# Two mixture-of-experts stages of a fused kernel: the POOL program written out and its indices converted at once, the router as stationary operand, eight places for gathered and for result rows

## The chip, the cores and the metric

One core of a Trainium2 chip runs the whole program; the other cores are idle. The metric is the device time of one execution in microseconds. PE is TensorE, DVE is VectorE, ACT is ScalarE, POOL is GpSimd, SP is SyncE; the last issues most of the plain DMAs.

## What is computed

The program is a two-layer network on 8 x 1024 tokens of 128 features, all in fp32. Six parts follow each other, each added to the residual `x`:

```
x = x + 0.5 * L0_ffn(layernorm(x))     # 8 small experts, top 2, and a shared one
x = x + L0_attn(layernorm(x))          # a selective scan, then gated chunked attention
x = x + 0.5 * L0_ffn(layernorm(x))
x = x + 0.5 * L1_ffn(layernorm(x))     # the changed stage, first time  (ffn_c)
x = x + L1_attn(layernorm(x))
x = x + 0.5 * L1_ffn(layernorm(x))     # the changed stage, second time (ffn_d)
```

The changed stage is `L1_ffn`: each token goes to the one expert of eight with the highest router logit.

```
logits = xf @ router_w + router_b                      # [8192, 8]
top1   = argmax(logits)
h      = gelu(xf @ W1[e] + b1[e], approximate=False)   # 128 -> 512
y      = h @ W2[e] + b2[e]                             # 512 -> 128, e = top1 of the token
```

## The kernel before

`stage_expert_ffn` (from line 1329) does this in four blocks of engine programs. Within a block each engine has a program of its own, written by hand, and the engines meet at semaphores; the order on an engine is the order of the code. The tokens stay in SBUF as `X`, 64 tiles of 128.

**Front** (lines 1382 to 1424, 1492 to 1499, 1514 to 1541). 16 blocks of 512 tokens. DVE normalises a block in two instructions (lines 125 and 127) into one of four places of `xn`; SP stores it to DRAM as `normalised_rows`; PE turns its four tiles into PSUM (`turn_block`, line 1523); ACT copies them to `xtp` (line 1499); PE multiplies each turned tile, as stationary operand, with the router, 8 moving columns (`route_logits`, line 1530); DVE adds the bias and keeps the logits as `lg` (line 1409). PE's order is: turn block i + 1, then the router products of block i.

**Routing** (lines 1426 to 1488, 1500 to 1511, 1542 to 1555). From the logits DVE, PE, ACT and POOL work out a sorted order of the tokens by expert, in 72 tiles of 128 places of which 71 can hold work. It leaves three tables: `expert` (the expert of each tile), `gather_row` and `scatter_row` (for each place the row to read and to write), the latter two in fp32.

**Tile loop** (lines 1558 to 1684). For each of 71 tiles:
- POOL gathers 128 rows of `normalised_rows` into one of R = 4 places of `xg` by an indirect DMA (line 1586). It first waits for `idx_ready`, with a semaphore instruction that counts up `gate` between the wait and the DMA.
- PE turns the tile (`turn`, line 1660), ACT copies it to `xt` (line 1638).
- DVE copies the expert's weights to `w1e` and `w2e` (lines 1618 and 1622), each with two places.
- PE makes the hidden values in four matmuls, each of two fp32 passes (line 1668), ACT applies the gelu (line 1645), PE multiplies with `w2e` (`downs`, line 1678).
- DVE converts the tile's column of `scatter_row` to integers in `s_idx` (line 1611), adds the bias into one of four places of `yt` (line 1612), and converts the gather indices of the tile four ahead to `g_idx` (line 1624), after the tile's place in `xg` is free.
- POOL scatters the 128 result rows to `expert_rows` (line 1591).

All four engines run this in a loop of four tiles a turn (`tiles`, and `pool.Fori` at line 1595), with tiles written out ahead of it. POOL's order is four gathers, then gather m + 4 and scatter m in turn.

**Residual** (lines 1687 to 1716): the rows come back by plain DMAs and DVE adds them to `X`. In the second run the result is stored as well.

Lines outside the stage that the prediction speaks of: 274 (products on POOL in the first feed-forward stage, four a block, with a `gate` count ahead of each block), 450 and 451 (its fp32 matmuls of 512 columns), 852 to 864 (projections of the scan, contractions over 128, 8 and 1 rows), 1321 (plain DMAs of POOL that load the experts' weights), 2137 (the second attention's products with 64 columns of weights).

Of the kernel before, what the change touches and what calls it, by code (L numbers as in the profile page):

```python
# [1328 lines left out]
def stage_expert_ffn(k, name, w, weights, n_dram, y_dram, out=None):  # L1329
# [17 lines left out]
    R = 4  # L1347
    n_rows = n_dram.rearrange("(t p) f -> p t f", p=P)
    y_rows = y_dram.rearrange("(t p) f -> p t f", p=P)
    with ExitStack() as ctx:  # L1350
# [3 lines left out]
        gather_row, scatter_row = sb("gather_row", [P, ROWS + R]), sb("scatter_row", [P, ROWS])  # L1354
        expert = sb("expert", [P, ROWS], I32)
        ps = k.ps
        with ExitStack() as part:
# [3 lines left out]
            xn, xtp = psb("xn", [P, NB, TB, D]), psb("xtp", [P, 2, BLOCK])  # L1361
            em8, lg, tmp, cum, oh = (psb(n, [P, T, E]) for n in ("em8", "lg", "tmp", "cum", "oh"))
# [5 lines left out]
            past = psb("past", [P, ROWS, E])  # L1368
            OG, OR = 8, 2
# [3 lines left out]
            (router_in, w_in, var_ready, std_ready, dve_step, xn_scaled, xn_ready, turned, xtp_ready, lg_done, lg_kept, oh_ready, ranks,  # L1373
             rows_ready, lanes_ready, laned, tiled, inverted, gate) = k.sems(
                part, name, "router_in w_in var_ready std_ready dve_step xn_scaled xn_ready turned xtp_ready lg_done lg_kept oh_ready ranks "
# [6 lines left out]
            with nc.Block() as block:  # L1382
# [15 lines left out]
                def _(dve):  # L1398
# [6 lines left out]
                    step(dve.memset(gather_row[:, ROWS:], 0.0))  # L1405

                    def keep_logits(i, u):
                        dve.wait_ge(lg_done, i + 3)
                        dve.tensor_tensor(lg[:, bass.ds(i * TB, TB), :], ps[:, 2 + u, 0:TB * E].rearrange("p (t e) -> p t e", e=E),
                                          rb[:].rearrange("p (a e) -> p a e", a=1).broadcast_to([P, TB, E]), ALU.add).then_inc(lg_kept, 1)  # L1410
# [5 lines left out]
                    with dve.Fori(0, NBLK // NB - 1) as turn:  # L1416
                        for b in range(NB):
                            i = turn * NB + b
                            dve.wait_ge(turned, i + 3)
                            dve.wait_ge(n_stored[b], turn * 16 + 16)  # L1420
                            normalise_block(k, dve, xn[:, b, :, :], i + NB, xn_scaled, xn_ready, i + NB)
                            keep_logits(i, b % 2)
                    for b in range(NB):
                        keep_logits(NBLK - NB + b, b % 2)

# [61 lines left out]
                    step(dve.scalar_tensor_tensor(out=scatter_row[:], in0=scatter_row[:], scalar=-1.0, in1=gather_row[:, 0:ROWS], op0=ALU.add, op1=ALU.add))  # L1487
                    step(dve.tensor_scalar(gather_row[:, 0:ROWS], gather_row[:, 0:ROWS], -1.0, 0.0, ALU.add, ALU.max))

                @block.scalar  # L1490
                def _(act):
                    ln_scale_act(k, act, var_ready, std_ready)
                    act.sem_inc(xtp_ready, 2)
                    with act.Fori(0, NBLK // 2) as half:
                        for u in range(2):
                            i = half * 2 + u
                            act.wait_ge(turned, i + 3)
                            act.wait_ge(lg_done, i + 1)
                            act.activation(xtp[:, u, :], ps[:, u, :], ACT.Copy).then_inc(xtp_ready, 1)
# [14 lines left out]
                def _(pe):  # L1514
                    pe.sem_inc(turned, 2)
                    pe.sem_inc(lg_done, 2)
                    pe.wait_ge(router_in, 16)

                    def turn_block(i, b):
                        pe.wait_ge(xn_ready, i + 1)  # L1520
                        pe.wait_ge(xtp_ready, i + 1)
                        for c in range(TB):
                            last = pe.transpose(ps[:, b % 2, c * P:(c + 1) * P], xn[:, b, c, :], k.ident[:])
# [9 lines left out]
                    turn_block(0, 0)  # L1533
                    with pe.Fori(0, NBLK // NB - 1) as turn:
                        for b in range(NB):
                            turn_block(turn * NB + b + 1, (b + 1) % NB)
                            route_logits(turn * NB + b, b % 2)
                    for b in range(NB - 1):
                        turn_block(NBLK - NB + b + 1, b + 1)
                        route_logits(NBLK - NB + b, b % 2)  # L1540
                    route_logits(NBLK - 1, (NB - 1) % 2)
# [16 lines left out]
        xg, xt = sb("xg", [P, R, D]), sb("xt", [P, 2, P])  # L1558
        w1e, w2e = sb("w1e", [P, 2, W1N]), sb("w2e", [P, 2, W2N])
        hid, yt = sb("hid", [P, 2, F]), sb("yt", [P, R, D])  # L1560
        g_idx, s_idx = sb("g_idx", [P, R], mybir.dt.uint32), sb("s_idx", [P, R], mybir.dt.uint32)
        (idx_ready, turned, xt_ready, w1_ready, w2_ready, up, gelu, down, y_ready, gate) = k.sems(
            ctx, name + "b", "idx_ready turned xt_ready w1_ready w2_ready up gelu down y_ready gate")
        gathered = k.sems(ctx, name + "b", " ".join(f"gathered{r}" for r in range(R)))
# [731 lines left out]
```

## Time and profile before

| | |
|---|---|
| median of 3 runs | 2264.67 us (2263.73 to 2266.45) |
| the profiled execution, its own time | 2267.13 us |
| its span (first to last instruction) | 2265.1 us |
| PE busy | 1792.9 us (79%) |
| DVE busy | 1427.8 us (63%) |
| POOL busy | 969.4 us (43%) |
| ACT busy | 963.5 us (43%) |
| front of the changed stage | 1273.8 to 1316.0, and 1951.5 to 1993.4 |
| its tile loop | 1358.0 to 1557.0, and 2035.6 to 2235.0 |

The whole program is a sequence of stages with different limits, so the shares of the span say little about one of them; the two stages in question are read by themselves. The busy time of PE overstates its work, since matmuls are pipelined and their ends are modelled: what counts there is the distance from one start to the next.

### The profile page before, as it was taken

To read this page: it belongs to the slowest core of one execution; us is meant where nothing else is said; L and a number is where in the kernel's file an instruction comes from. 1 tells how busy PE (TensorE), PEld (TensorE's weight loads), DVE (VectorE), ACT (ScalarE), POOL (GpSimd) and SP (SyncE) were. 2 spreads that over 40 slices of the span, in tenths; PEclk is the share of its full clock that TensorE was granted. 3 is DMA by queue.
4 is the path that set the end of the run, shared out by engine and by line. 5 is a ranking of instruction groups with operands and counts; after the bars stand their busy time and mean duration, and the time that the engine had idled before them with its cause. 6 is when DMAs were issued, how large, how long until landed. Compare 5 with 4: busy or idle time off the path is not lost. (4 is left out here: it accounts for less than half of the span.)

```text
span 2265.1 us, 33254 instructions
## 1 busy us (share of the span) xinstructions
PE 1792.9 (79%) x8608; PEld 1165.1 (51%) x8608; DVE 1427.8 (63%) x3030; ACT 963.5 (43%) x2116; POOL 969.4 (43%) x714
## 2 busy tenths in 40 slices
PE   4999957888887668869999848883659999838883
PEld 3666623333333235546666737773526566737772
DVE  5555369999999937775554574555754545674553
ACT  2333265565655337753332115552434334315551
POOL 0433338888888622113333027773011110037772
PEclk9999959999999989988999759997769999759997
DMA  3422224444434400015333201113000000201115
GB/s 103 105 63 68 60 92 141 138 140 138 132 131 149 139 16 1 0 38 141 76 76 76 70 13 45 50 49 96 17 1 1 1 0 0 74 11 47 50 49 168
DMA packets 106946, 156.54 MB, mean 69 GB/s; under 512 B 20108, under 2 KB 65256, under 8 KB 106872
## 3 DMA queue, kind: packets, MB, share of 16 engines
q1 hardware_dynamic: 87672, 127.90, 19.9%
q0 software_dynamic: 10608, 23.50, 3.8%
q10 hardware_dynamic: 8592, 4.26, 0.6%
q8 instruction: 34, 0.56, 0.1%
q14 instruction: 40, 0.33, 0.1%
HBM read 132.67 MB, written 22.94 MB: 69 GB/s over the span
## 5 line engine op out<-in xcount | busy, mean ns | idle before, releaser
L829 POOL TENSOR_TENSOR scan_dec<-scan_dec,scan_c_all 128x1024 f32<-128x1024 f32 x128 | 300.9, 2359 | 92.2 <-DVE scan_dec L687 92.2
L687 DVE TENSOR_TENSOR_SCAN scan_dec<-scan_dec,ps 128x1024 f32<-128x1024 f32 x128 | 292.8, 2287 | 13.2
L890 PE MATMUL ps<-scan_dec,ident 128*128 128x512 f32 x512 | 253.5, 623 | 1.1 <-ACT Y L785 1.1
L680 DVE TENSOR_TENSOR ps<-scan_dtu,ps 128x1024 f32<-128x1024 f32 x128 | 157.4, 1230 | 24.6 <-PE ps L877 11.4
L781 ACT ACTIVATE scan_dec<-scan_dt,scan_a_neg 128x1024 f32<-128x1024 f32 x128 | 144.8, 1143 | 52.5 <-PE ps L890 41.8
L877 PE MATMUL ps<-scan_bc,scan_sel 128*128 128x512 bf16 x256 | 83.5, 410 | 102.7 <-DVE ps L680 100.1
L274 POOL TENSOR_TENSOR ffn_a_hid<-ffn_a_prod,ffn_a_coef 128x512 f32<-128x512 f32 x64 | 82.5, 1304 | 186.8 <-DMA ffn_a_coef<-expert_rows 101.8
L1993 POOL TENSOR_TENSOR attn_tp<-attn_powers,attn_feats 128x1280 f32 x14 | 32.6, 2331 | 285.9 <-PE ps L2129 285.9
L890 PEld LDWEIGHTS ps<-scan_dec,ident 128*128 128x128 f32 x512 | 101.2, 199 | 94.9 <-issue 72.6
L274 POOL TENSOR_TENSOR ffn_b_hid<-ffn_b_prod,ffn_b_coef 128x512 f32<-128x512 f32 x64 | 82.6, 1308 | 149.9 <-DVE ffn_b_prod L343 85.3
L397 ACT ACTIVATE ffn_b_silu<-ps 128x512 f32<-128x512 f32 x80 | 47.8, 597 | 155.4 <-PE ps L451 155.4
L397 ACT ACTIVATE ffn_a_silu<-ps 128x512 f32<-128x512 f32 x80 | 47.8, 597 | 152.2 <-PE ps L451 152.2
L877 PEld LDWEIGHTS ps<-scan_bc,scan_sel 128*128 128x128 bf16 x256 | 17.9, 99 | 182.3 <-DVE ps L680 176.4
L1645 ACT ACTIVATE ffn_d_hid<-ps,ffn_d_w1e 128x128 f32<-128x128 f32 x284 | 88.5, 370 | 40.7 <-PE ps L1668 40.5
L1645 ACT ACTIVATE ffn_c_hid<-ps,ffn_c_w1e 128x128 f32<-128x128 f32 x284 | 88.5, 370 | 39.5 <-PE ps L1668 39.5
L2068 ACT ACTIVATE attn_lg<-attn_lg,attn_top 128x128 f32<-128x128 f32 (+3 forms) x64 | 49.5, 774 | 109.9 <-DVE attn_top L2020 109.7
L352 DVE SCALAR_TENSOR_TENSOR X<-ps,X 128x512 f32 (+1 forms) x32 | 22.1, 691 | 102.6 <-PE ps L465 102.6
L450 PE MATMUL ps<-ffn_b_xt,ffn_b_wg 128*128 128x512 f32 (+1 forms) x160 | 85.2, 614 | 0.7 <-DVE ffn_b_prod L343 0.7
L450 PE MATMUL ps<-ffn_a_xt,ffn_a_wg 128*128 128x512 f32 (+1 forms) x160 | 84.3, 609 | 0.7 <-DVE ffn_a_prod L343 0.7
L1591 POOL DMA_INDIRECT expert_rows<-ffn_d_yt,ffn_d_s_idx x71 | 71.7, 1009 | 30.0 <-issue 20.2
L1591 POOL DMA_INDIRECT expert_rows<-ffn_c_yt,ffn_c_s_idx x71 | 71.3, 1004 | 30.6 <-issue 18.9
L1586 POOL DMA_INDIRECT ffn_c_xg<-normalised_rows,ffn_c_g_idx x72 | 73.1, 1016 | 26.2 <-issue 18.6
(463 smaller groups left out, 4439.1 us busy)
## 6 DMA issues: line engine op xcount, KB each, us to landing
scan_c_all<-normalised_rows SPq DMA_DIRECT2D x128, 512.0 KB, 3.7
ffn_a_coef<-expert_rows SPq DMA_DIRECT2D x32, 512.0 KB, 7.9
ffn_b_coef<-expert_rows SPq DMA_DIRECT2D x32, 512.0 KB, 7.9
normalised_rows<-ffn_c_xn SPq DMA_DIRECT2D x16, 256.0 KB, 2.3
ffn_c_y_in<-expert_rows SPq DMA_DIRECT2D x16, 256.0 KB, 2.9
normalised_rows<-ffn_d_xn SPq DMA_DIRECT2D x16, 256.0 KB, 2.3
ffn_d_y_in<-expert_rows SPq DMA_DIRECT2D x16, 256.0 KB, 5.2
out_x<-X ACTq DMA_DIRECT2D x16, 256.0 KB, 5.5
```

Of the source, the lines that this page charges most:

```text
L274: pool.tensor_tensor(hid[:, u, j, :], prod[:, u, j, :], coef[:, c, j, :], ALU.mult).then_inc(scaled, 1)
L397: act.activation(silu[:, (u + j) % 2, :], ps[:, (u + j) % 2, :], ACT.Silu).then_inc(siluq, 1)
L450: pe.matmul(ps[:, b, :], wg[:, j * P:(j + 1) * P], x_in, start=True, stop=True)
L680: dve.tensor_tensor(two(2), dtu[:, u, :], two(0), ALU.mult).then_inc(inc_done, 1)
L687: dve.tensor_tensor_scan(out=dec[:, n % RS, :], data0=dec[:, n % RS, :], data1=two(2), initial=0.0, op0=ALU.mult, op1=ALU.add).then_inc(sc ...
L781: act.activation(dec[:, n % RS, :], dt[:, u, :], ACT.Exp, scale=a_neg[:, n:n + 1]).then_inc(dec_ready, 1)
L829: pool.tensor_tensor(dec[:, n % RS, :], dec[:, n % RS, :], c_all[:, n % CB, :], ALU.mult).then_inc(out_done, 1)
L877: last = pe.matmul(ps[:, h, :], sel[:, n, :], bc[:, u, h * BLOCK:(h + 1) * BLOCK], start=True, stop=True)
L890: last = pe.matmul(ps[:, 4 + h, :], k.ident[:], dec[:, n % RS, h * BLOCK:(h + 1) * BLOCK], start=n == 0, stop=n == N - 1)
L1586: pool.indirect_dma_start(xg[:, r, :], None, n_dram[:, :], bass.IndirectOffsetOnAxis(g_idx[:, r:r + 1], 0)).then_inc(gathered[r], 16)
L1591: pool.indirect_dma_start(y_dram[:, :], bass.IndirectOffsetOnAxis(s_idx[:, r:r + 1], 0), yt[:, r, :], None).then_inc(scattered[r], 16)
L1645: act.activation(hid[:, s, c * P:(c + 1) * P], hidden(c, s), ACT.Gelu, bias=w1e[:, s, F + c:F + c + 1]).then_inc(gelu, 1)
```

## The change

Three things change in `stage_expert_ffn`; the residual part keeps its four places.

1. **Front.** The router (8 columns) is now the stationary operand and the turned block of 512 tokens the moving one: one matmul a block, whose result stands as 8 rows of 512. ACT copies these rows to SBUF (`lgt`), and PE turns them back in four transposes of [8, 128] (`turn_logits`), one block later. The loops of the front are written out.
2. **Indices.** The two last instructions of the routing write `g_idx` and `s_idx` for all 72 tiles as integers. The casts in the loop are gone.
3. **POOL's program** is written out tile by tile, waits directly on `turned` and `y_ready` with constants, and has no `gate` count. `xg` and `yt` have eight places. Eight gathers come first; then gather m + 8 and scatter m - 2 in turn. DVE, ACT and PE loop over eight tiles a turn.

```diff
-    R = 4
+    RG, RY = 8, 8
...
-        gather_row, scatter_row = sb("gather_row", [P, ROWS + R]), sb("scatter_row", [P, ROWS])
+        g_idx, s_idx = sb("g_idx", [P, ROWS], mybir.dt.uint32), sb("s_idx", [P, ROWS], mybir.dt.uint32)
...
+            lgt = psb("lgt", [E, 2, BLOCK])
...
-                    step(dve.memset(gather_row[:, ROWS:], 0.0))
...
-                    step(dve.scalar_tensor_tensor(out=scatter_row[:], in0=scatter_row[:], scalar=-1.0, in1=gather_row[:, 0:ROWS], op0=ALU.add, op1=ALU.add))
-                    step(dve.tensor_scalar(gather_row[:, 0:ROWS], gather_row[:, 0:ROWS], -1.0, 0.0, ALU.add, ALU.max))
+                    step(dve.tensor_scalar(g_idx[:], gather_row[:], -1.0, 0.0, ALU.add, ALU.max))
+                    step(dve.scalar_tensor_tensor(out=s_idx[:], in0=scatter_row[:], scalar=-1.0, in1=gather_row[:], op0=ALU.add, op1=ALU.add))
...
+                    def keep_router(i):
+                        act.wait_ge(lgt_done, i + 1 + 2)
+                        act.wait_ge(lg_done, i + 1)
+                        act.activation(lgt[:, i % 2, :], ps[0:E, 2 + i % 2, :], ACT.Copy).then_inc(lgt_ready, 1)
+
+                    for i in range(NBLK):
+                        act.wait_ge(turned, i + 3)
+                        act.wait_ge(lgt_done, i + 1)
+                        act.activation(xtp[:, i % 2, :], ps[:, i % 2, :], ACT.Copy).then_inc(xtp_ready, 1)
+                        if i > 0:
+                            keep_router(i - 1)
+                    keep_router(NBLK - 1)
...
-                    def route_logits(i, u):
+                    def route_logits(i):
                         pe.wait_ge(xtp_ready, i + 3)
+                        pe.wait_ge(lgt_ready, i + 1)
+                        pe.matmul(ps[0:E, 2 + i % 2, :], router[:], xtp[:, i % 2, :], start=True, stop=True).then_inc(lgt_done, 1)
+
+                    def turn_logits(i):
+                        pe.wait_ge(lgt_ready, i + 3)
                         pe.wait_ge(lg_kept, i + 1)
                         for c in range(TB):
-                            last = pe.matmul(ps[:, 2 + u, c * E:(c + 1) * E], xtp[:, u, c * P:(c + 1) * P], router[:], start=True, stop=True)
+                            last = pe.transpose(ps[:, 4 + i % 2, c * E:(c + 1) * E], lgt[:, i % 2, c * P:(c + 1) * P], k.ident[0:E, 0:E])
                         last.then_inc(lg_done, 1)
...
+                    turn_block(0)
+                    for i in range(NBLK):
+                        if i + 1 < NBLK:
+                            turn_block(i + 1)
+                        route_logits(i)
+                        if i > 0:
+                            turn_logits(i - 1)
+                    turn_logits(NBLK - 1)
...
-                def gather(m, r):
-                    pool.wait_ge(idx_ready, m + 1)
-                    pool.sem_inc(gate, 1)
-                    pool.indirect_dma_start(xg[:, r, :], None, n_dram[:, :], bass.IndirectOffsetOnAxis(g_idx[:, r:r + 1], 0)).then_inc(gathered[r], 16)
+                def gather(m):
+                    if m >= RG:
+                        pool.wait_ge(turned, m - RG + 1)
+                    pool.indirect_dma_start(xg[:, m % RG, :], None, n_dram[:, :], bass.IndirectOffsetOnAxis(g_idx[:, m:m + 1], 0)).then_inc(gathered[m % RG], 16)
...
-                for m in range(R):
-                    gather(m, m)
-                with pool.Fori(0, (ROWS - R) // R) as turn:
-                    for r in range(R):
-                        gather(turn * R + (R + r), r)
-                        scatter(turn * R + r, r)
-                for m in range(ROWS - R, WORK):
-                    scatter(m, m % R)
+                for m in range(RG):
+                    gather(m)
+                for m in range(WORK + 2):
+                    if m + RG < ROWS:
+                        gather(m + RG)
+                    if m >= 2:
+                        scatter(m - 2)
...
                 def finish(m, r, s, q):
                     dve.wait_ge(down, m + 3)
-                    if not (isinstance(q, int) and q == 0):
-                        dve.wait_ge(scattered[r], q * 16)
-                    dve.tensor_copy(s_idx[:, r:r + 1], scatter_row[:, bass.ds(m, 1)])
-                    dve.tensor_tensor(yt[:, r, :], ps[:, 4 + s, 0:D], w2e[:, s, NF * D:], ALU.add).then_inc(y_ready, 1)
+                    used = q * (RG // RY) + r // RY
+                    if not (isinstance(used, int) and used == 0):
+                        dve.wait_ge(scattered[r % RY], used * 16)
+                    dve.tensor_tensor(yt[:, r % RY, :], ps[:, 4 + s, 0:D], w2e[:, s, NF * D:], ALU.add).then_inc(y_ready, 1)
...
-                    dve.wait_ge(turned, m + 1)
-                    dve.tensor_copy(g_idx[:, r:r + 1], gather_row[:, bass.ds(m + R, 1)]).then_inc(idx_ready, 1)
```

On PE, in the front of the first of the two stages, before (`xn` is the normalised block, `ident` the identity, `xtp` the turned block; a row with "x4" stands for four instructions in a row):

```order
L1523 MATMUL ps<-ident,ffn_c_xn 128x128 x4
L1527 REGISTER_ALU
L1530 MATMUL ps<-ffn_c_router,ffn_c_xtp 128x8 x4
L1523 MATMUL ps<-ident,ffn_c_xn 128x128 x4
L1527 REGISTER_ALU
L1530 MATMUL ps<-ffn_c_router,ffn_c_xtp 128x8 x4
```

And the same place in the changed program:

```order
L1530 MATMUL ps<-ident,ffn_c_xn 128x128 x8
L1536 MATMUL ps<-ffn_c_xtp,ffn_c_router 8x512
L1530 MATMUL ps<-ident,ffn_c_xn 128x128 x4
L1536 MATMUL ps<-ffn_c_xtp,ffn_c_router 8x512
L1542 MATMUL ps<-ident,ffn_c_lgt 128x8 x4
L1530 MATMUL ps<-ident,ffn_c_xn 128x128 x4
L1536 MATMUL ps<-ffn_c_xtp,ffn_c_router 8x512
L1542 MATMUL ps<-ident,ffn_c_lgt 128x8 x4
```

Four router products a block became one, with four transposes of the logits behind it, a block later.

On POOL, at the start of the tile loop, before:

```order
L1586 DMA ffn_c_xg<-normalised_rows,ffn_c_g_idx 128x128 x4
L1595 UNCONDITIONAL_BRANCH
L1595 ISA
L1586 DMA ffn_c_xg<-normalised_rows,ffn_c_g_idx 128x128
L1589 REGISTER_ALU
L1591 DMA expert_rows<-ffn_c_yt,ffn_c_s_idx 17408x128
L1584 REGISTER_ALU
L1586 DMA ffn_c_xg<-normalised_rows,ffn_c_g_idx 128x128
```

And in the changed program:

```order
L1596 DMA ffn_c_xg<-normalised_rows,ffn_c_g_idx 128x128 x11
L1600 DMA expert_rows<-ffn_c_yt,ffn_c_s_idx 17408x128
L1596 DMA ffn_c_xg<-normalised_rows,ffn_c_g_idx 128x128
L1600 DMA expert_rows<-ffn_c_yt,ffn_c_s_idx 17408x128
L1596 DMA ffn_c_xg<-normalised_rows,ffn_c_g_idx 128x128
```

The first scatter moved from behind the fifth gather to behind the eleventh, and nothing stands between the DMAs. The semaphore instructions that count up `gate`, one ahead of each DMA of before, are not among the rows of this view.

## Rows read from the trace of the kernel before

**Rows 1.** Busy time by stretch: us, busy (x instructions) by engine, PE clock, DMA share, GB/s

```profile
1273.80:1316.00 42.20, 39.76 (x192) 39.29 (x192) 24.73 (x51) 9.56 (x16) 0.00 (x0) 0.50 0.36 101
...
2035.60:2235.00 199.40, 166.73 (x1208) 144.80 (x1208) 99.11 (x355) 102.57 (x357) 144.67 (x143) 0.98 0.18 47
```

**Rows 2.** Timeline of PE in the front: start us, duration us, instruction

```profile
1277.87 1.71 PE L1530 MATMUL ps<-ffn_c_router,ffn_c_xtp 128*128 128x8 f32 x8
1279.43 1.09 PE L1523 MATMUL ps<-ident,ffn_c_xn 128*128 128x128 f32 x4
1280.32 1.71 PE L1530 MATMUL ps<-ffn_c_router,ffn_c_xtp 128*128 128x8 f32 x8
```

**Rows 3.** Line 1409: count, ns min/median/max, first and last start

```profile
L1409 DVE TENSOR_TENSOR ffn_c_lg<-ps,ffn_c_rb x16: 183/191/193, 1280.9 to 1315.7; 128x32 f32 x12, 128x32 f32<-128x32 f32 x4
```

**Rows 4.** Timeline of POOL in the loop: also idle before and releaser

```profile
1458.35 1.05 POOL L1586 DMA_INDIRECT ffn_c_xg<-normalised_rows,ffn_c_g_idx  x1 [0.30 <-issue]
```

**Rows 5.** Timeline of PE, start of the tile loop

```profile
1368.37 1.06 PE L1668 MATMUL ps<-ffn_c_xt,ffn_c_w1e 128*128 128x128 f32 x8
...
1370.35 0.82 PE L1668 MATMUL ps<-ffn_c_xt,ffn_c_w1e 128*128 128x128 f32 x5
```

**Rows 6.** Timeline of PE, start of the second small-expert stage

```profile
1030.06 1.91 PE L451 MATMUL ps<-ffn_b_xt,ffn_b_wu 128*128 128x512 f32 x2
1031.77 1.90 PE L450 MATMUL ps<-ffn_b_xt,ffn_b_wg 128*128 128x512 f32 x2
```

**Rows 7.** Timeline of PE's weight loads, first block of the front

```profile
1276.96 0.71 PEld L1523 LDWEIGHTS ps<-ident,ffn_c_xn 128*128 128x128 f32 x4 [0.60 <-DVE ffn_c_xn L127]
```

**Rows 8.** Timeline of PE's weight loads in the scan

```profile
297.01 0.50 PEld L856 LDWEIGHTS ps<-scan_raw,scan_dtw 8*128 8x128 f32 x2 [0.33 <-ACT scan_raw L731]
299.01 0.50 PEld L852 LDWEIGHTS ps<-scan_xn,scan_xpw 128*128 128x128 f32 x2 [1.50 <-issue]
```

**Rows 9.** Timeline of PE in the scan

```profile
303.78 2.08 PE L864 MATMUL ps<-scan_vw,scan_xn 128*128 128x128 f32 x8
305.79 2.07 PE L861 MATMUL ps<-scan_vb,scan_ones 1*128 1x512 f32 x2
```

**Rows 10.** Timeline of POOL, first scatter and end of the loop

```profile
1369.76 1.00 POOL L1591 DMA_INDIRECT expert_rows<-ffn_c_yt,ffn_c_s_idx  x1 [4.94 <-DVE ffn_c_g_idx L1624]
...
1552.91 0.97 POOL L1591 DMA_INDIRECT expert_rows<-ffn_c_yt,ffn_c_s_idx  x1 [1.41 <-DVE ffn_c_yt L1612]
1554.22 0.97 POOL L1591 DMA_INDIRECT expert_rows<-ffn_c_yt,ffn_c_s_idx  x1 [0.34 <-issue]
```

**Rows 11.** The page's costliest groups: count | busy us, mean ns | idle before

```profile
L1591 POOL DMA_INDIRECT expert_rows<-ffn_c_yt,ffn_c_s_idx x71 | 71.3, 1004 | 30.6 <-issue 18.9
L1586 POOL DMA_INDIRECT ffn_c_xg<-normalised_rows,ffn_c_g_idx x72 | 73.1, 1016 | 26.2 <-issue 18.6
```

**Rows 12.** Timeline, first instructions of the loop

```profile
1357.49 0.17 DVE L1626 CAST ffn_c_g_idx<-ffn_c_gather_row 128x4 uint32<-128x4 f32 x1 [0.54 <-PEq L1382]
1358.56 1.13 POOL L1586 DMA_INDIRECT ffn_c_xg<-normalised_rows,ffn_c_g_idx  x1 [4.54 <-DVE ffn_c_g_idx L1626]
...
1360.00 0.97 POOL L1586 DMA_INDIRECT ffn_c_xg<-normalised_rows,ffn_c_g_idx  x1 [0.30 <-issue]
```

**Rows 13.** POOL: plain DMAs (groups by line, 1010 to 1130), products (timeline)

```profile
L1321 POOL DMA_DIRECT2D expert_w<-in_L_ffn_W x8 | 6.1, 765 | 0.0
...
1047.77 9.86 POOL L274 TENSOR_TENSOR ffn_b_hid<-ffn_b_prod,ffn_b_coef 128x512 f32<-128x512 f32 x8 [21.78 <-DMA ffn_b_coef<-expert_rows]
```

**Rows 14.** Timeline of DVE, the result that the scatter at 1552.91 waits for

```profile
1551.84 0.28 DVE L1612 TENSOR_TENSOR ffn_c_yt<-ps,ffn_c_w2e 128x128 f32<-128x128 f32 x1
```

**Rows 15.** Second attention: timeline of PE, then busy time by stretch

```profile
1670.56 5.17 PE L2137 MATMUL ps<-attn_tpt,attn_wc 128*64 128x512 f32 x6 [0.87 <-DVE attn_tpt L2038]
...
1676.00:1680.00 4.00, 2.12 (x14) 1.42 (x15) 1.97 (x3) 0.36 (x1) 0.96 (x1) 1.00 0.00 0
```

**Rows 16.** Scan: busy time by stretch

```profile
300.00:310.00 10.00, 9.18 (x24) 4.56 (x22) 3.79 (x5) 8.62 (x15) 2.78 (x3) 0.50 0.55 186
```

More of the change, by code:

```diff
@@ L1415, in _ @@
                     dve.wait_ge(w_in, len(loads) * 16)
[L1416 to L1424, printed above, removed]
+                    for i in range(NB, NBLK):
+                        dve.wait_ge(turned, i - NB + 1 + 2)
+                        dve.wait_ge(n_stored[i % NB], i // NB * 16)
+                        normalise_block(k, dve, xn[:, i % NB, :, :], i, xn_scaled, xn_ready, i)
+                        keep_logits(i - NB, i % 2)
+                    for i in range(NBLK - NB, NBLK):
+                        keep_logits(i, i % 2)
                     step(dve.tensor_copy(row_bf[:], row_no[:]))
@@ L1493, in _ @@
                     act.sem_inc(xtp_ready, 2)
[L1494 to L1499, printed above, removed]
+                    act.sem_inc(lgt_ready, 2)
+                    def keep_router(i):
[9 more added lines that the diff above has]
+                    keep_router(NBLK - 1)
                     for i in range(T // OG):
@@ L1555, in _, with tiles @@
                         last.then_inc(inverted, 1)
-        xg, xt = sb("xg", [P, R, D]), sb("xt", [P, 2, P])
+        xg, xt = sb("xg", [P, RG, D]), sb("xt", [P, 2, P])
         w1e, w2e = sb("w1e", [P, 2, W1N]), sb("w2e", [P, 2, W2N])
[L1560 to L1564, printed above, removed]
-        scattered = k.sems(ctx, name + "b", " ".join(f"scattered{r}" for r in range(R)))
-        PEEL = WORK % R + R
+        hid, yt = sb("hid", [P, 2, F]), sb("yt", [P, RY, D])
+        (turned, xt_ready, w1_ready, w2_ready, up, gelu, down, y_ready, gate) = k.sems(
+            ctx, name + "b", "turned xt_ready w1_ready w2_ready up gelu down y_ready gate")
+        gathered = k.sems(ctx, name + "b", " ".join(f"gathered{r}" for r in range(RG)))
+        scattered = k.sems(ctx, name + "b", " ".join(f"scattered{r}" for r in range(RY)))
+        PEEL = WORK % RG + RG
         def hidden(c, s):
             return ps[:, 2 + s + 4 * (c // 2), (c % 2) * P:(c % 2 + 1) * P]
-        def tiles(engine, body, first=0):
-            for m in range(first, PEEL):
-                body(m, m % R, m // R)
-            with engine.Fori(0, (WORK - PEEL) // R) as turn:
-                for v in range(R):
-                    body(turn * R + (PEEL + v), (PEEL + v) % R, turn + (PEEL + v) // R)
+        def tiles(engine, body):
+            for m in range(PEEL):
+                body(m, m % RG, m // RG)
+            with engine.Fori(0, (WORK - PEEL) // RG) as turn:
+                for v in range(RG):
+                    body(turn * RG + (PEEL + v), (PEEL + v) % RG, turn + (PEEL + v) // RG)
         with nc.Block() as block:
@@ L1668, in body @@
                         pe.matmul(hidden(c, s), w1e[:, s, c * P:(c + 1) * P], xt[:, s, :], start=True, stop=True).then_inc(up, 1)
[L1669 removed]
+                    turn(m + 1, (r + 1) % RG, 1 - s, q + (r + 1) // RG)
                     if not (isinstance(m, int) and m < 1):
```

37 lines of the change are left out of this document (14 added, 23 removed).

## The prediction

> **What bounds the kernel now.** The busy time by stretch comes first [rows 1]. The changed stage runs twice, and each time has a front of 42 us (the first row is that of the first run), a routing part of as much (not touched, apart from three small DVE instructions) and the tile loop of 199 us (the second row, of the second run). In the front the two PE columns are nearly full, and the granted clock is 0.50, the lower of the two levels (1.2 GHz). In the loop the clock is 0.98, PE has gaps, and POOL is busy for 144.7 us in 143 instructions.
>
> Next, the order of time on PE in the front [rows 2]. A block is eight router passes (two for each fp32 product of 8 columns; 1277.87 to 1279.43, 1.56 us) and four transposes (to 1280.32, 0.89 us), with no idle between: 2.45 us a block. DVE and ACT wait for PE: the last of 16 logit blocks is kept at 1315.7, and ACT's copy takes 9.56 / 16 = 0.60 us of a period [rows 1, 3]. So the front is bound by PE, and a step that PE gains or loses is paid 15 times.
>
> Then POOL in the loop: gather, 0.30, scatter, 0.30, gather, all along, whether the issue takes 0.97 or 1.05 us [rows 4, 12]. That is some 2.6 us for a tile, and PE waits for gathers. The unhindered chain is shorter: once the clock is up, two successive hidden products start 1.98 us apart [rows 5]. POOL bounds the loop.
>
> **The front's new PE work.** The transposes stay, 0.89 us. The router product becomes one matmul of 512 columns, two fp32 passes: at the same clock 1030.06 to 1031.77, 1.71 us [rows 6]. So exchanging the operands alone saves nothing at 1.2 GHz; it costs 0.15 more than the eight short passes. New are the four transposes of the [8, 128] logits, each a load of 128 columns of weights and 8 moving columns. The trace of before has none. Its nearest rows are the transposes of the first block, whose four loads take 0.71 us in all [rows 7]. I take 0.71 for the four. Lower end 0.53 (three spacings of 0.18), upper end 0.89 (as dear as the transposes of xn). That the contraction has only 8 rows doesn't help: two loads of 8 rows take 0.50 us, as do two of 128 rows [rows 8]. The Trainium skill says the same (TensorE: Matmul & The Clock Gate, LDWEIGHTS): the time goes by the columns loaded and not by the rows. By its P / 1.2 four loads would be 0.43 us, an estimate; the period below would then be 3.4 us.
>
> There is a further price. Where PE goes from a product of few rows to one of 128, and back, the starts lie further apart than the streaming asks for: eight short passes of 128 rows and the 1-row product after them start 2.01 us apart, where as many columns stream in 1.71 [rows 6, 9]. Two such changes stand in each block now. I take 0.4 for the two, since one of them stands behind short transposes with less to drain; ends 0 and 0.6. New period: 0.89 + 1.71 + 0.71 + 0.40 = 3.71 us, ends 3.13 and 4.09.
>
> Beside it ACT copies 8 x 512 a block, as long as its other copy or less: 1.2 of 3.7 us, hidden. DVE needs 24.7 / 16 = 1.5 us a block [rows 1] and loses its loop arithmetic, hidden as well.
>
> The end of the front: the first router product still starts at 1277.87. Fifteen periods later, less the transposes that the last step lacks (0.89) and the logits' turn that the first lacks (1.1), it has 1.71 for the product, 0.85 for copy and handovers, 1.1 for the last turn and 0.2 to DVE. 1277.87 + 55.65 - 1.99 + 3.86 = 1335.4 against 1315.7: 19.7 us later. With the ends of the period: 11 and 25. Both stages: **+39 us** (22 to 50).
>
> **The tile loop.** POOL keeps its 143 issues. The index casts go from DVE (0.15 us each, two a tile) to two instructions ahead of the loop; DVE has 99 of 199 us to do [rows 1], so that gains nothing by itself. What counts is POOL's idle. It waits 4.94 us for the first scatter, because after five gathers the next place in program order is that scatter; at the end it waits again, the last time 1.41 [rows 10]. With eight gathers at once and the scatters ten issues behind, eleven gathers stand ahead of the first scatter: 11 x 1.31 = 14.4 us, to 1373, and the result scattered at 1369.76 now is there by then. And at the end ten scatters are left, so POOL is never early. The loop is then 73.1 + 71.3 [rows 11] + 142 x 0.30 = 187.0 us, against 196.6 from 1358.56 to the last scatter's end at 1554.22 + 0.97 [rows 10, 12]: 9.6 us less. What is late next: a result place is taken again after eight scatters. The wait for it falls on DVE, with the loads of the next weights behind it; but then PE runs up to POOL's pace only, which it does anyway. The start loses one cast and its handover: of the 1.07 us from 1357.49 to the first gather [rows 12] 0.6 by my choice (ends 0.17 and 1.07). Sum: 10.2 a stage, **-20 us**.
>
> The change also takes away the counting instruction between a wait and each DMA of POOL. Does the 0.30 go with it? It is the same in the prologue [rows 12], with no register arithmetic, as in the loop, so it doesn't come from the arithmetic, and the sequencer must run ahead. Plain DMAs of POOL, without that instruction, follow each other with no idle; but products of POOL with one in every fourth place also do (eight in 9.86 us) [rows 13]. I take it that the gap belongs to the indirect DMA and stays: 0. Ends: 0, and all 0.30.
>
> Sum: +39 - 20 = +19 us on the profiled execution's 2267.1 us, 2286; the median of the runs shown is 2.5 us lower, so **2283 us**. This case's own range, from 22 - 20 with a little of the gap gone, to 50 - 18: 2262 to 2297.
>
> **Rivals.** *The gap goes* (faster). POOL's period falls to 1.01 + 1.01 = 2.02 us, and the chain of 1.98 meets it; I take 2.15. From the third tile at 1368.4, 68 tiles and 5 us of tail: 1519.6 instead of 1555.2, 36 us a stage. 39 - 72 = -33: 2232 us. It decides as soon as the gap shrinks by more than 0.07 us an issue, since 142 of them then pay for the front. For it: after a real wait the scatter starts 0.79 us behind its release (1551.84 + 0.28 to 1552.91) [rows 10, 14], so the steps between are not short. Against: the products of POOL. *Half the gap goes*: 39 - 20 - 43 = -24, 2241 us.
>
> *The front warms up.* PE would stand at 1.86 us a block, and the front would end 6 us earlier than now, the first blocks still at the old clock: -12 - 20 = -32, 2233 us. For it: PE is full, and six long passes of 64 weight columns, 5.17 us on end after an idle PE, were enough: behind them the clock is 1.00 [rows 15]. Against: the front of now is just as full at 0.50, and so were 300 to 310, where products of 128 rows made up half the time and those of 1 and 8 rows the rest [rows 9, 16]. In the new front 1.71 of 3.7 us is a product, less than half, and of 8 weight columns. The Trainium skill says (same page, Part 4) that transposes don't count as activity for the gate; by that rule, the trace agrees, since 1.56 of 2.45 us in very short passes beside transposes stayed at 1.2 GHz. Its Part 1, that a busy array is let up to 2.4 GHz, would give this rival's time if the long product counts in full.
>
> *The order matters more than the sum*: if each step of the front waited for ACT's new copy (0.60 + 0.25 us), a block would be 4.5 us and the end 2308. But a whole router step lies between copy and use; 3 in 100, within the first case's share.
>
> **How the numbers follow.** Within 0.2% (4.5 us) is about what a measurement here can't tell from none. First case 0.55: slower 0.48, same 0.07 (its lower end). Gap gone 0.23, half gone 0.12 (0.02 of it same), warm front 0.10. Faster 0.43, same 0.09, slower 0.48. The range goes from below 2232 to the upper end of the first case: 2228 to 2296. It leaves out both deeper combinations and the last bit of the first case.
>
> **What would show it.** Front: PE at 0.50, a repeat of 3.7 us, and the logits' last keep some 20 us later. If the repeat is near 2.5 or below, my clock or the turn's price is wrong. Loop: POOL's rows with idle 0.30 and no wait over 1 us, last scatter 10 us earlier relative to the first gather. If the idle reads 0.0 to 0.1, the rival is right and PE is the fuller engine of the loop.

## The result, and the profile after

The changed kernel takes 2229.14 us (median of 4 runs, 2225.02 to 2230.17); the kernel before, run beside it, 2264.2. The ratio is 0.984, 95% interval 0.9823 to 0.9857: faster by 35 us. The forecast of 2283 us, slower, was wrong in its sign. What happened is the rival "the front warms up", at 0.10 the least likely of the four, with the tile loop as the first case had it.

Busy time by stretch in the profile of the changed kernel: the front of the first of the two stages, two half microseconds in it, and the tile loop of the second stage (us, then busy time of PE, PE's weight loads, DVE, ACT and POOL with their counts, granted clock, DMA share, GB/s):

```profile
1273.80:1310.00 36.20, 33.15 (x160) 14.26 (x160) 24.43 (x52) 18.93 (x32) 0.00 (x0) 0.88 0.42 119
1281.50:1282.00 0.50, 0.50 (x2) 0.00 (x0) 0.00 (x0) 0.03 (x1) 0.00 (x0) 0.50 0.17 47
1282.50:1283.00 0.50, 0.50 (x6) 0.48 (x7) 0.12 (x2) 0.47 (x1) 0.00 (x0) 1.00 0.73 210
2007.50:2194.50 187.00, 158.81 (x1208) 142.99 (x1208) 90.36 (x213) 102.16 (x357) 142.19 (x143) 0.97 0.18 51
```

The clock goes from 0.50 to 1.00 at 1282.2; in the front of before it stayed at 0.50 [rows 1]. The timeline of PE over the same place shows a block at either level (start us, us, line, instruction):

```profile
1275.64 1.09 PE L1530 MATMUL ps<-ident,ffn_c_xn 128*128 128x128 f32 x4 [8.08 <-DVE ffn_c_xn L127]
1276.93 1.12 PE L1530 MATMUL ps<-ident,ffn_c_xn 128*128 128x128 f32 x4 [0.20 <-DVE ffn_c_xn L127]
1277.97 1.88 PE L1536 MATMUL ps<-ffn_c_xtp,ffn_c_router 128*8 128x512 f32 x2
1279.78 1.12 PE L1530 MATMUL ps<-ident,ffn_c_xn 128*128 128x128 f32 x4
1280.83 1.67 PE L1536 MATMUL ps<-ffn_c_xtp,ffn_c_router 128*8 128x512 f32 x2
1282.43 0.41 PE L1542 MATMUL ps<-ident,ffn_c_lgt 8*128 8x8 f32 x4
1282.77 0.66 PE L1530 MATMUL ps<-ident,ffn_c_xn 128*128 128x128 f32 x4
1283.36 1.02 PE L1536 MATMUL ps<-ffn_c_xtp,ffn_c_router 128*8 128x512 f32 x2
1284.31 0.41 PE L1542 MATMUL ps<-ident,ffn_c_lgt 8*128 8x8 f32 x4
1284.66 0.66 PE L1530 MATMUL ps<-ident,ffn_c_xn 128*128 128x128 f32 x4
```

At 1.2 GHz product and turns take 1.81 and 1.05 us (the starts 1277.97, 1279.78, 1280.83). At 2.4 GHz a whole block, from 1282.43 to 1284.31, takes 1.88 us: 0.34 for the logits' turn, 0.59 for the turns, 0.95 for the product. Before it was 2.45 [rows 2]. The logits' last keep, line 1410, comes 6.3 us earlier [rows 3]:

```profile
L1410 DVE TENSOR_TENSOR ffn_c_lg<-ps,ffn_c_rb x16: 190/191/192, 1282.9 to 1309.4; 128x32 f32<-128x32 f32 x16
```

POOL's timeline at the start and the end of the first tile loop:

```profile
1351.69 1.07 POOL L1596 DMA_INDIRECT ffn_c_xg<-normalised_rows,ffn_c_g_idx  x1 [4.18 <-SPq L1590]
1353.06 0.98 POOL L1596 DMA_INDIRECT ffn_c_xg<-normalised_rows,ffn_c_g_idx  x1 [0.30 <-issue]
...
1364.34 0.94 POOL L1596 DMA_INDIRECT ffn_c_xg<-normalised_rows,ffn_c_g_idx  x1 [0.30 <-issue]
1365.58 1.00 POOL L1600 DMA_INDIRECT expert_rows<-ffn_c_yt,ffn_c_s_idx  x1 [0.30 <-issue]
...
1534.17 0.96 POOL L1600 DMA_INDIRECT expert_rows<-ffn_c_yt,ffn_c_s_idx  x1 [0.30 <-issue]
```

And the groups of its DMAs by line (count, busy us, mean ns, idle before and its releasers):

```profile
L1596 POOL DMA_INDIRECT ffn_c_xg<-normalised_rows,ffn_c_g_idx x72 | 70.5, 979 | 25.8 <-issue 20.7 <-SPq L1590 4.2 <-PE ps L1665 0.9
L1600 POOL DMA_INDIRECT expert_rows<-ffn_c_yt,ffn_c_s_idx x71 | 70.9, 999 | 21.6 <-issue 20.4 <-DVE ffn_c_yt L1620 0.9 <-DMA expert_rows<-ffn_c_yt,ffn_c_s_idx 0.3
```

The idle is 0.30 or 0.31 us everywhere behind the first gather, the first scatter waits for nothing, and neither do the last ones [rows 10 to 12]. The first gather starts at 1351.69, and the loop takes 70.5 + 70.9 + (25.8 - 4.2) + 21.6 = 184.6 us against 196.6.

So the first stage gained 6.3 us in the front, 0.6 between the last keep and the first gather (42.9 before, 42.3 now) and 12.0 in the loop: 18.9. The second stage's rows give 7.0, 0.4 and 10.8, and both stages together 37.1 of the 37.9 us by which the spans differ (2265.1 and 2227.2).

### The profile page after: what moved, and what is told of

Its sections match the earlier page's. It is cut to its first block and busy times, and to the rows that moved or that the text cites. A ratio compares the mean times of both kernels' runs of the same rounds, so it can differ in the third digit from the quotient of the medians.

```text
span 2227.2 us, 31520 instructions
## 1 busy us (share of the span) xinstructions
PE 1759.8 (79%) x8544; PEld 1108.5 (50%) x8544; DVE 1409.0 (63%) x2742; ACT 982.0 (44%) x2148; POOL 963.1 (43%) x714
## 5 line engine op out<-in xcount | busy, mean ns | idle before, releaser
L451 PE MATMUL ps<-ffn_b_xt,ffn_b_wu 128*128 128x512 f32 (+1 forms) x160 | 82.8, 599 | 0.0
L451 PE MATMUL ps<-ffn_a_xt,ffn_a_wu 128*128 128x512 f32 (+1 forms) x160 | 82.6, 598 | 0.0
L1596 POOL DMA_INDIRECT ffn_d_xg<-normalised_rows,ffn_d_g_idx x72 | 71.4, 991 | 25.7 <-issue 21.3
```

The source lines that it names most:

```text
L451: pe.matmul(ps[:, 2 + b, :], wu[:, j * P:(j + 1) * P], x_in, start=True, stop=True).then_inc(gated, 1)
L1596: pool.indirect_dma_start(xg[:, m % RG, :], None, n_dram[:, :], bass.IndirectOffsetOnAxis(g_idx[:, m:m + 1], 0)).then_inc(gathered[m % RG] ...
```

## The experiments

All were run beside the kernel before. "Front" below is the time from the first turn to the last keep of the logits, first and second stage: 40.0 and 40.0 us before, 33.8 and 33.0 in the changed kernel. "Loop" is from the first gather to the last scatter's end.

**1. The two parts alone.** `e1_front_only` is the kernel before with the changed front (`keep_logits`, `keep_router`, `turn_block`, `route_logits`, `turn_logits`), `e2_loop_only` the changed kernel with the front of before.

> The kernel before with the new front alone (router stationary, one product of 512 columns a block, logits turned back). Theory (the clock rises in the new front): a block takes 1.88 us, the last keep of the logits comes 6 us earlier, and the whole is 12 to 14 us faster than before, 2251 us. Rival (the front alone is slower, and the gain came with the loop's part): PE stays at 0.50, a block is 3.1 us or more, 20 to 40 us slower than before.

> The changed kernel with the front of before. Theory: the indices, POOL's order and the places give 12 us a stage (first scatter without a wait, last scatter 184 to 187 us behind the first gather), 23 to 26 us in all, 2239 to 2241 us; the front's period is 2.45 us at 0.50. Rival (part of the loop's gain came from the earlier or warmer front): less than 18 us.

Measured: e1 2254.16 us, ratio 0.9951 (0.9936 to 0.9967), 11 us faster; fronts 33.7 and 32.8. e2 2243.17 us, ratio 0.9897 (0.9882 to 0.9913), 22 us faster; fronts 40.0. Both are 1 us short of what was expected of them. The parts add up (11 + 22 = 33 of 35) and don't need each other. The front alone is faster, which the forecast's +39 us denied.

**2. Where the loop's 12 us come from.** `e8_gate_back`:

```diff
                 def gather(m):
                     if m >= RG:
                         pool.wait_ge(turned, m - RG + 1)
+                    pool.sem_inc(gate, 1)
...
                 def scatter(m):
                     pool.wait_ge(y_ready, m + 1)
+                    pool.sem_inc(gate, 1)
```

> The changed kernel with the instruction that counts up gate back between each wait and each indirect DMA of POOL. Theory (the 0.30 us between two issues belongs to the indirect DMA): the idle stays 0.30, no difference, within 3 us of the changed kernel. Rival (the count costs time, and something else took its place): the idle grows to 0.35 or more, 14 us slower or more.

Measured: 2231.29 us, ratio 0.9843 (0.9824 to 0.9863), the changed kernel's within its interval. In POOL's timeline the idle is what it was:

```profile
1401.09 0.96 POOL L1597 DMA_INDIRECT ffn_c_xg<-normalised_rows,ffn_c_g_idx  x1 [0.30 <-issue]
1402.36 0.99 POOL L1602 DMA_INDIRECT expert_rows<-ffn_c_yt,ffn_c_s_idx  x1 [0.30 <-issue]
```

The 0.30 us stand behind an indirect DMA with the count and without it; the count costs nothing that the times can show (2 us, with intervals that overlap).

`e10_order_back`:

```diff
-    RG, RY = 8, 8
+    RG, RY = 4, 4
...
-                for m in range(WORK + 2):
+                for m in range(WORK):
                     if m + RG < ROWS:
                         gather(m + RG)
-                    if m >= 2:
-                        scatter(m - 2)
+                    scatter(m)
```

> The changed kernel with four places for gathered and for result rows and POOL's order of before (gather m + 4, scatter m), still written out, with indices converted ahead and no gate count. Theory (the loop's gain is the order: the wait of 4.94 us ahead of the first scatter and those in its train and at the end): the wait is back, a loop is 8 to 11 us longer, 16 to 22 us slower than the changed kernel, 2245 to 2251 us. Rival (it came from the code written out and the casts that are gone): within 5 us of the changed kernel, 2229 to 2234 us.

Measured: 2242.46 us, ratio 0.9884 (0.9864 to 0.9904): 13 us slower than the changed kernel, between the two forecasts. The loops take 190.7 and 191.7 us, 6 more each than in the changed kernel (184.6 and 185.5), where 8 to 11 were expected. POOL waits again where it did before, and at the end too:

```profile
1361.16 1.22 POOL L1600 DMA_INDIRECT expert_rows<-ffn_c_yt,ffn_c_s_idx  x1 [3.50 <-DVE ffn_c_yt L1619]
...
1539.93 0.97 POOL L1600 DMA_INDIRECT expert_rows<-ffn_c_yt,ffn_c_s_idx  x1 [1.48 <-DVE ffn_c_yt L1619]
```

With four places the loops of DVE, ACT and PE are four tiles a turn again, too. So the order, with its places and these longer turns, is worth 6 us a stage; how the 6 divide among them was not measured. The other 6 of the first stage came with POOL's code written out and the casts that left the loop: the first scatter's result is there 1.6 us sooner behind the first gather, the issues are 2.0 us shorter in sum (142.4 against 144.4), and some 4 us of smaller waits are gone, the 1.6 among them. Written-out code and casts were not separated.

**3. The clock, warmed ahead.** `e3_warm_ahead` adds this to the changed kernel, `e4_warm_short` to e2's kernel with its old front:

```diff
+                    for j in range(7):
+                        pe.matmul(ps[:, 6, :], k.ident[:], k.X[:, 0:TB, :].rearrange("p t d -> p (t d)"), start=True, stop=True)
                     pe.wait_ge(router_in, 16)
```

> The changed kernel with seven added products of 512 fp32 columns on PE in each of the two fronts, into a PSUM bank that nobody reads, ahead of the first turn, while PE waits for the first normalised block. Theory (the first 4.3 us of long products in the front let the clock up, and a busy PE keeps it): the clock is 1.00 from the first turn on, the front ends 2.5 to 3.5 us earlier than in the changed kernel, 5 to 7 us in all, 2222 to 2224 us. Rival (the clock is granted by what the front itself does): it falls to 0.50 within the front's first blocks or the products delay the first turn; 2229 us or more.

> The front of before (eight passes of 8 columns a block) beside the new loop, with the same seven products ahead. Theory A (once up, the clock stays while PE has no idle): PE needs 1.2 us a block, DVE's 1.5 us bounds it, the front ends 12 us or more earlier than before, and the whole is near 2215 us, better than the changed kernel. Theory B (the clock goes by long products, which the old front lacks): it falls back to 0.50 some 4 us after the last of them, the period is 2.45 us again, and the whole is within 5 us of the loop part alone, 2235 to 2241 us.

Measured: e3 2226.17 us, ratio 0.9824 (0.9809 to 0.9839); the clock reads 1.00 throughout, and the fronts take 30.9 us each, 2.9 and 2.1 less than in the changed kernel. In the whole that is 3 us, and the interval overlaps that of the changed kernel: the clock and the fronts show the effect, the total alone does not. e4 2241.26 us, ratio 0.989 (0.9874 to 0.9906), 2 us below e2, with intervals that overlap; fronts 37.4 and 38.4. PE's timeline of e4, and behind it its busy time by stretch over the first 6 us:

```profile
1277.94 0.66 PE L1525 MATMUL ps<-ident,ffn_c_xn 128*128 128x128 f32 x4
1278.43 0.96 PE L1532 MATMUL ps<-ffn_c_router,ffn_c_xtp 128*128 128x8 f32 x8
1279.27 0.66 PE L1525 MATMUL ps<-ident,ffn_c_xn 128*128 128x128 f32 x4
1280.88 1.03 PE L1532 MATMUL ps<-ffn_c_router,ffn_c_xtp 128*128 128x8 f32 x8 [0.95 <-DVE ffn_c_lg L1409]
...
1284.98 1.71 PE L1532 MATMUL ps<-ffn_c_router,ffn_c_xtp 128*128 128x8 f32 x8
1286.55 1.09 PE L1525 MATMUL ps<-ident,ffn_c_xn 128*128 128x128 f32 x4
1287.43 1.72 PE L1532 MATMUL ps<-ffn_c_router,ffn_c_xtp 128*128 128x8 f32 x8
```

```profile
1275.60:1281.60 6.00, 4.62 (x40) 4.17 (x38) 5.65 (x11) 2.39 (x4) 0.00 (x0) 1.00 0.62 175
```

From a clock of 1.00, blocks of 1.33 us went back to 0.50 at 1282, and the block to 2.45. In this front the clock falls even when it starts at 1.00. What let it fall is open: PE ran the short passes, but it was also idle for 1.4 of the 6 us ahead of the fall, 0.95 of them waiting for DVE. So theory A, which speaks of a PE without idle, was not put to its test. What is shown is the other direction: once the clock was down, a PE with next to no idle (29.94 of the 30 us from 1283 on) did not bring it back, and neither did it in the kernel before (37.13 of 37.13 us, 1277.87 to 1315). The time of theory B came, though its "long products" turned out to be too narrow, as the next runs show.

**4. What counts for the clock.** Four kernels add work to PE that nobody reads. e5 and e6 put it into the kernel before; e6 has `router[0:E, :]` and `xtp[0:E, u, :]` in the added line:

```diff
                             last = pe.matmul(ps[:, 2 + u, c * E:(c + 1) * E], xtp[:, u, c * P:(c + 1) * P], router[:], start=True, stop=True)
+                            if c == 0:
+                                pe.matmul(ps[0:E, 6, :], router[:], xtp[:, u, :], start=True, stop=True)
```

e7 turns each block of the changed kernel twice:

```diff
+                        for c in range(TB):
+                            pe.transpose(ps[:, 6, c * P:(c + 1) * P], xn[:, i % NB, c, :], k.ident[:])
                         for c in range(TB):
                             last = pe.transpose(ps[:, i % 2, c * P:(c + 1) * P], xn[:, i % NB, c, :], k.ident[:])
```

e9 puts eight more transposes into each block of the kernel before:

```diff
+                        for c in range(8):
+                            pe.transpose(ps[:, 6, c % TB * P:(c % TB + 1) * P], xn[:, b, c % TB, :], k.ident[:])
                         for c in range(TB):
                             last = pe.transpose(ps[:, b % 2, c * P:(c + 1) * P], xn[:, b, c, :], k.ident[:])
```

> The kernel before with one more product per block of its front, router (128 x 8) stationary and the turned block (512 columns) moving, into a PSUM bank that nobody reads. At 1.2 GHz it is 1.71 us more on the bounding engine. Theory (long products over 128 rows let the clock up, whatever stands beside them): the clock rises to 1.00 some 4 to 6 us into the front, a block takes 2.0 to 2.2 us, so that more work is 3 to 4 us faster a stage, 2257 to 2261 us. Rival (the long product must be most of what PE does: here it would be 1.7 of 4.2 us at 1.2 GHz, against two thirds at the entry of the changed front): PE stays at 0.50, 4.2 us a block, 52 us slower, 2317 us.

> As e5_dummy_128, but the added product contracts over 8 rows alone (router rows 0 to 7, block rows 0 to 7): the same 512 columns and the same time. Theory (rows count: products of 8 and 1 rows did not lift the clock in the scan): stays at 0.50, 4.2 to 4.5 us a block, 50 to 60 us slower than before, 2315 to 2325 us. Rival (columns streamed count, whatever their rows): as e5_dummy_128.

> The changed kernel with each block of the front turned twice, the first time into a PSUM bank that nobody reads: four more transposes a block. At 1.2 GHz the long product is then 1.71 of 3.5 us in the first steps and of some 4.5 us later. Theory (half of the time in long products is enough): the clock rises at the third or fourth product, a block then takes 2.3 to 2.5 us, 2243 to 2250 us. Rival (what mattered was that products were two thirds of PE's time in the first steps): stays at 0.50, 4.2 to 4.6 us a block, 35 us or more later per stage, over 2295 us.

> The kernel before (eight passes of 8 columns a block, no long product) with eight more transposes per block of the front, into a PSUM bank that nobody reads: as much time at 1.2 GHz as the added product of e5_dummy_128, 1.7 us. Theory (transposes let the clock up as products do, since it rose in e7_double_turns before the first product; the eight short passes do not, because PE spends them on loading weights): the clock rises within 7 us of the first turn, a block takes 1.9 to 2.4 us, 2262 to 2276 us in all. Rival (transposes do not count): stays at 0.50, 4.2 us a block, 2317 us.

e5: 2275.25 us, ratio 1.0046 (1.0029 to 1.0063). The clock rises at 1284, 4 us behind the first turn, and a block takes 2.33 us; fronts 39.6 and 39.5, with 1.71 us (at 1.2 GHz) of work more in each block. The theory of the clock stood, but its time did not: the whole came out 9 us slower than before, though the fronts are 0.4 and 0.5 us shorter. In its profile 4.4 us of that lie ahead of the first changed stage (first turn 1280.1 against 1275.7), the rest in stretches that the edit doesn't touch. Such stretches vary from profile to profile: the one from the first tile loop to the second front takes 398.1 us before, 400.0 here, 396.2 in the changed kernel and 403.6 in e9. But a median of ten runs that lies 9 us higher is not explained by that. For the clock the fronts are the better witness than the totals.

e6: 2327.66 us, ratio 1.0268 (1.0249 to 1.0286), 3 us above the range of the theory of the rows, with its clock and its period (4.35 us a block). The row of its front by stretch:

```profile
1280.00:1340.00 60.00, 60.00 (x196) 36.62 (x196) 18.60 (x37) 8.36 (x14) 0.00 (x0) 0.50 0.21 57
```

PE is "busy" for 60.00 of 60 us and the clock stays at 0.50. The same product over 128 rows lifted it.

e7: 2245.05 us, ratio 0.9899 (0.9878 to 0.9919), as forecast, but not for the reason forecast; fronts 39.0 and 40.2. PE's timeline:

```profile
1275.37 1.09 PE L1530 MATMUL ps<-ident,ffn_c_xn 128*128 128x128 f32 x4 [8.08 <-DVE ffn_c_xn L127]
1276.25 1.06 PE L1532 MATMUL ps<-ident,ffn_c_xn 128*128 128x128 f32 x4
1277.10 1.06 PE L1530 MATMUL ps<-ident,ffn_c_xn 128*128 128x128 f32 x4
1277.95 0.91 PE L1532 MATMUL ps<-ident,ffn_c_xn 128*128 128x128 f32 x4
1278.80 1.02 PE L1538 MATMUL ps<-ffn_c_xtp,ffn_c_router 128*8 128x512 f32 x2
```

And its busy time by stretch at that place:

```profile
1278.00:1278.50 0.50, 0.50 (x4) 0.50 (x3) 0.50 (x1) 0.00 (x0) 0.00 (x0) 0.50 1.03 291
1278.50:1279.00 0.50, 0.50 (x4) 0.21 (x3) 0.47 (x2) 0.10 (x1) 0.00 (x0) 0.92 0.28 77
```

The clock goes up at 1278.6, before the first long product starts: up to sixteen transposes in a row did it, 3.2 us from the first. In the second stage it rose only at 1947.6, 5.7 us behind the first turn and after one long product. So for transposes alone e7 gives one stage; e9 gives two more.

e9, without any long product: 2258.59 us, ratio 0.9968 (0.9955 to 0.9981), 8 us faster than before with eight transposes more in every block, and 3 us below the range expected. Fronts 36.5 and 36.2, which is 7.3 us of the 8. (The profiled execution itself took 2266.40 us, most of the difference in the stretch of 403.6 us named above.) Two stretches:

```profile
1277.00:1278.00 1.00, 1.00 (x9) 1.00 (x8) 0.96 (x3) 0.60 (x1) 0.00 (x0) 0.81 0.62 174
...
1290.00:1300.00 10.00, 10.00 (x95) 10.00 (x95) 7.16 (x15) 2.41 (x5) 0.00 (x0) 1.00 0.45 123
```

And PE's timeline once the clock is up:

```profile
1283.49 1.07 PE L1523 MATMUL ps<-ident,ffn_c_xn 128*128 128x128 f32 x8
1284.39 0.60 PE L1525 MATMUL ps<-ident,ffn_c_xn 128*128 128x128 f32 x4
1284.83 0.96 PE L1532 MATMUL ps<-ffn_c_router,ffn_c_xtp 128*128 128x8 f32 x8
1285.64 1.07 PE L1523 MATMUL ps<-ident,ffn_c_xn 128*128 128x128 f32 x8
```

Three times the transposes, and the block is 2.16 us, shorter than the 2.45 of before. In the second stage the clock rises at 1956.6, 2.7 us behind the first turn, and there too the first router pass comes later, at 1957.88. Transposes over 128 rows lift the clock, and beside eight short passes they hold it.

**5. A version that beats both.** `e11_short_held4` and `e12_short_held2` are e4's kernel with four and two transposes more in each block, written as in e9.

> Kernel e4_warm_short (new loop, front of before, seven products ahead) with four more transposes per block. At 2.4 GHz a block is then 1.33 + 0.44 = 1.77 us against 1.88 of the changed front. Theory (the clock is held by the columns that PE streams, transposes or products): it stays 1.00 through the front, 1 to 2 us a stage better than e3_warm_ahead, 2222 to 2225 us. Rival (it needs long products, or more than half of the time): falls to 0.50 some 7 us into the front, 3.3 us a block, 2262 us or more.

> The same with two more transposes per block: 1.55 us a block at 2.4 GHz, about DVE's pace of 1.53. Theory (held): 4 to 5 us a stage better than e3_warm_ahead, 2215 to 2220 us. Rival (too little is streamed, as in e4_warm_short): falls to 0.50 some 7 us into the front, 2.9 us a block, 2250 us or more.

Measured: e11 2219.84 us, ratio 0.9797 (0.9777 to 0.9816), the fastest of all and 9 us below the changed kernel (0.984, 0.9823 to 0.9857: the intervals don't meet). PE's timeline, and behind it the row of line 1409:

```profile
1279.15 0.63 PE L1525 MATMUL ps<-ident,ffn_c_xn 128*128 128x128 f32 x4
1279.62 0.60 PE L1527 MATMUL ps<-ident,ffn_c_xn 128*128 128x128 f32 x4
1280.06 0.96 PE L1534 MATMUL ps<-ffn_c_router,ffn_c_xtp 128*128 128x8 f32 x8
1280.87 0.63 PE L1525 MATMUL ps<-ident,ffn_c_xn 128*128 128x128 f32 x4
```

```profile
L1409 DVE TENSOR_TENSOR ffn_c_lg<-ps,ffn_c_rb x16: 182/184/192, 1277.9 to 1301.0; 128x32 f32 x12, 128x32 f32<-128x32 f32 x4
```

A block is 1.72 us, at 1.00 throughout, and both fronts take 28.1 us, 2.8 less than e3's, where 1 to 2 were expected. e12: 2231.25 us, ratio 0.9852 (0.9826 to 0.9879). The same instructions fell to 0.50 at 1282.6 in the first stage and held 1.00 in the second, in one execution (busy time by stretch: the first 6 us of either front, then what followed):

```profile
1275.95:1281.95 6.00, 5.42 (x48) 4.98 (x46) 5.65 (x11) 2.39 (x4) 0.00 (x0) 1.00 0.61 175
1942.90:1948.90 6.00, 5.41 (x48) 4.93 (x46) 5.65 (x11) 2.39 (x4) 0.00 (x0) 1.00 0.63 178
1285.00:1315.00 30.00, 30.00 (x149) 30.00 (x147) 13.64 (x28) 5.97 (x10) 0.00 (x0) 0.50 0.31 88
1945.00:1965.00 20.00, 19.62 (x177) 19.05 (x177) 18.28 (x39) 7.71 (x13) 0.00 (x0) 1.00 0.62 177
```

Its fronts took 42.1 and 26.0 us. Work and idle were alike in these first 6 us (5.42 and 5.41 us busy), so they did not decide it; what did is open. Neither theory held alone. From e4 over e12 to e11 the idle shrinks as the transposes grow (1.4, 0.6 and 0 of the first 6 us), so these runs don't say which of the two holds the clock. e11 is faster all the same.

## Why the prediction was wrong

**The step that failed** is the one that set the front's clock: "Against: the front of now is just as full at 0.50 ... In the new front 1.71 of 3.7 us is a product, less than half, and of 8 weight columns." Three things in it were wrong.
- *Just as full.* The front of before is full in the profile, but its eight short passes stream 8 columns each between loads of 128 columns of weights. Beside four transposes a block they don't lift the clock, with PE full: e4 after its fall, and the kernel before. The busy columns do not tell this, neither PE nor PEld: e9 reads 10.00 of 10 us in both at a clock of 1.00, and e6 reads 60.00 and 36.62 of 60 at 0.50. What differs between these fronts is what the instructions are.
- *Transposes left out.* I counted only the product. The transposes over 128 rows count as well (e7, e9), so the product and the turns of a new block both work for the clock. Whether the logits' turn over 8 rows does was not tested. The Trainium skill (TensorE: Matmul & The Clock Gate, Part 4) says that transposes don't count as activity for the clock gate. I wrote that the trace agrees; it did not show that, since the short passes beside them explain the 0.50 as well. e9's trace disagrees, for fp32 transposes: 0.81 at 1277 to 1278 with nothing but transposes since 1274.15, then 1.00. The measurement decides.
- *8 weight columns.* They did not keep the product from counting: e5 differs from the kernel before by one such product a block, and its clock rises where that of before stays down. The changed front holds 1.00 with them (0.95 of 1.88 us a block).

The stretch 300 to 310 [rows 9, 16] was read rightly in one respect. Products over few rows do little for the clock: e6 stays at 0.50 with 512 columns over 8 rows, where e5 rises with 512 over 128. That they do nothing at all was not shown. The Trainium skill's Part 1 of the same page, that a busy array is let up to 2.4 GHz, gave the right outcome; but "busy" can't be the busy time of a profile, since e6 reads 60.00 of 60 us at 0.50.

**The front's terms, at the level where they were measured.** Product at 1.2 GHz: 1.71 forecast, 1.81 to the next start; turns 0.89 forecast, 1.05 to the next start. The 0.26 on top stand where product and turns change places, both over 128 rows (e1 has the same starts, 1.80 and 1.05 us apart); I had put such a price (0.40) down to the change of rows alone. The logits' turn was never seen at 1.2 GHz; at 2.4 it is 0.34. A front that stayed cold was therefore not measured, and the +39 us stays a sum. With twice 0.34 for the turn, an estimate, a cold block would be 3.54 us, still 1.1 us more than before: the clock alone turned the sign. The rival's own working came out well: 1.86 us a block (1.88), the front 6 us earlier (6.3 and 7.0), -12 us in all (e1: 11).

**The loop's terms.** The order and the idle came as forecast: first scatter without a wait, 0.30 untouched, POOL still the bound. 187.0 us was forecast, 184.6 measured; the issues are 3.0 us less, 141.4 instead of 144.4, and the idle 0.6 us more. The start's 0.6 was 0.6 and 0.4. The term was -20 us, e2 measured 22. The reason was only in part right: order and places are worth 6 us a stage of the 9.6 put down to them (e10), and the rest of the gain came with code and casts that were given nothing. *The gap goes* and *half the gap goes*, 0.35 together, fell with the changed kernel's own profile, where 0.30 stands without the count; e8 shows that the count costs nothing either way.

**The chances.** The clock has two levels, and a front whose bound scales with it comes out near 1.9 us (measured) or 3.7 us (by the sum) a block. A +39 against -12 hung on the reading of two stretches at 0.50, neither of which held the new mix of instructions, and 0.10 for the other side was too little.

## What to carry to other kernels

Before a stage is priced at TensorE's clock of before, ask what its matmuls are: here products of 512 columns over 128 rows and transposes lifted the clock (e5, e7, e9), while the same product over 8 rows did not (e6), and eight short passes beside four transposes a block did not either, though PE read full. Where a stage sits at 1.2 GHz with PE as its bound, work added only for the clock can pay: four idle transposes a block and seven products ahead took the old front from 40 to 28 us. It need not pay: e5 shortened the fronts by 0.4 and 0.5 us and came out 9 us slower in the whole. In a loop bound by one queue's issues, put as many issues ahead of the first dependent one as its result needs to arrive; here that took the wait of 4.94 us away.

## What the hardware showed that I had not expected

- Fp32 transposes of 128 x 128, with no product among them, lifted the clock from 0.50 to 1.00, 3.2 us behind the first of them in e7 and 3.2 and 2.7 us in e9. Twelve a block beside eight short passes held it (e9).
- The moment of the rise is not fixed by the work: the same front rose 6.6 us behind the first turn in the first stage of the changed kernel (1275.6 to 1282.2) and 5 us behind it in the second (1932.6 to 1937.5), and 3.5 us behind it in the first stage of e8, which has the same front; in e12 the same work held the clock in one stage and lost it in the other.
- An indirect DMA of POOL has 0.30 us of idle behind it, with loop arithmetic and count in between (before), with the count alone (e8) or with neither (the changed kernel). The 143 of them with this idle fill the changed loop's 184.6 us.
